# Graph network: four gather buffers in the last stage, coefficients in one piece per partition, a semaphore for each buffer of the first stores

## The edit

Stage C's gathers get four buffers in place of two: the half of `gat` that holds destination rows in stage A is used as well. The gather of group g+4 waits for the turn of group g. Each buffer has a semaphore of its own, and TensorE's loop of the last stage is unrolled by four. `coef_dram` is laid out by group, so that the eight rows of coefficients of a group are one run of 16,000 bytes for each partition, in place of eight of 2,000; this holds for stages B and C. The stores of the first two groups' marks in stage P signal one semaphore for each buffer in place of a common one, and group 2 waits for the store of group 0 alone, group 3 for that of group 1.

```diff
-        coef_dram = dram("coef_dram", [R1, E])
+        coef_dram = dram("coef_dram", [NG * R1 * GE])
...
-        st_first = sem("st_first")
+        st_first = [sem("st_first0"), sem("st_first1")]
...
+        g_m = [sem(f"g_m{b}") for b in range(4)]
...
         def coefs_of(i, r0, n):
-            return coef_dram[r0:r0 + n, bass.ds(i * GE, GE)]
+            return coef_dram[bass.ds(i * (R1 * GE) + r0 * GE, n * GE)]
...
+        def gathered(b):
+            return gat[:, b % 2, b // 2 * TG:b // 2 * TG + TG, :]
...
             def store_runs(i, q):
-                done = st_first if type(i) is int and i < 2 else st_runs[q]
+                done = (st_first if type(i) is int and i < 2 else st_runs)[q]
...
                 if type(i) is int and i == 3:
-                    sp.wait_ge(st_first, 64)
-                    load_edges(0, 0)
-                    load_edges(1, 1)
+                    for half in range(2):
+                        sp.wait_ge(st_first[half], 32)
+                        load_edges(half, half)
...
-                sp.dma_start(coefs_of(i, 0, R1), coeft[:, q, :]).then_inc(st_coef[q], 16)
+                sp.dma_start(coefs_of(i, 0, R1).rearrange("(r e) -> r e", e=GE), coeft[:, q, :]).then_inc(st_coef[q], 16)
...
-            gather_m(tab2, 0, 0, 0, 1)
-            gather_m(tab2, 1, 0, 1, 1)
-            gather_m(tab2, 2, 1, 0, 1)
+            def gather_last(g):
+                q = g % 2
+                pool.wait_ge(m_gT[q], uses(q) + (g // 2 - 1 if g > 3 else 0))
+                for j in range(TG):
+                    pool.indirect_dma_start(
+                        out=gathered(g % 4)[:, j, :], out_offset=None, in_=tab2,
+                        in_offset=bass.IndirectOffsetOnAxis(ap=sidx[:, g, j:j + 1], axis=0),
+                    ).then_inc(g_m[g % 4], 16)
+
+            for g in range(4):
+                gather_last(g)
...
-                    if x_[0] == "I" and ahead3(i, k, q):
-                        gather_m(tab2, *ahead3(i, k, q), 1)
+                    if x_[0] == "I" and i + 4 < NG:
+                        gather_last(i + 4)
...
-                act.dma_start(coefb[:, q, :, :],
+                act.dma_start(coefb[:, q, :, :].rearrange("p b e -> p (b e)"),
                               coefs_of(i, l * B1, B1).partition_broadcast(128)).then_inc(ld_coef[q], 16)
...
-                        pe.wait_ge(g_s[q], (k + 1 + (1 + l) * uses(q)) * 64)
+                        if l:
+                            f, c = four
+                            f, b = (f + 1, c - 4) if c > 3 else (f, c)
+                            pe.wait_ge(g_m[b], (f + 1) * 64)
+                        else:
+                            b = q
+                            pe.wait_ge(g_s[q], (k + 1 + uses(q)) * 64)
                         reuse(pe, m_t if l else m_g, i)
-                        turn_rows(turn_bank, gat[:, q, :, :]).then_inc(m_gT[q], 1)
+                        turn_rows(turn_bank, gathered(b)).then_inc(m_gT[q], 1)
...
-                if l:
-                    each_group(pe, one, 3)
-                else:
-                    each_four(pe, one, 2, 7)
+                each_four(pe, one, 2, 7)
...
                         elif i > 1:
-                            dve.wait_ge(st_first, 64)
+                            dve.wait_ge(st_first[q], 32)
```

More of the change, by code:

```diff
@@ L598, in _, with gather_m @@
             every_group(pass_a)
-            def gather_m(tab, i, k, q, l):
+            def gather_m(tab, i, k, q):
                 pool.wait_ge(slots_ready, 1)
-                reuse(pool, m_gT[q], k + (uses(q) if l else 0))
+                reuse(pool, m_gT[q], k)
                 gather(i, q, 0, tab, sidx, g_s)
@@ L609, in _ @@
             pool.wait_ge(t_x1[1], uses(1))
-            gather_m(tab1, 0, 0, 0, 0)
-            gather_m(tab1, 1, 0, 1, 0)
-            gather_m(tab1, 2, 1, 0, 0)
+            gather_m(tab1, 0, 0, 0)
+            gather_m(tab1, 1, 0, 1)
+            gather_m(tab1, 2, 1, 0)
             def pass_b(i, k, q):
@@ L616, in pass_b @@
                     if x_[0] == "I" and ahead3(i, k, q):
-                        gather_m(tab1, *ahead3(i, k, q), 0)
+                        gather_m(tab1, *ahead3(i, k, q))
             every_group(pass_b)
@@ L971, in _, with messages @@
             each_group(pe, pass_a)
-            def messages(x_, group, l):
+            def messages(x_, group, l, four):
                 if group is None:
@@ L1012, in two_halves, with one @@
                 for x_ in stream("N", 3) + stream("M", B1 + LEAD):
-                    messages(x_, (0, 0, 0), l)
+                    messages(x_, (0, 0, 0), l, (0, 0))
                 for x_ in stream("N", 3):
-                    messages(x_, (1, 0, 1), l)
-                def one(i, k, q, four=None):
+                    messages(x_, (1, 0, 1), l, (0, 1))
+                def one(i, k, q, four):
                     for x_ in order:
@@ L1021, in one @@
                         elif x_[0] in "MN":
-                            messages(x_, message_group(x_[0], i, k, q), l)
+                            messages(x_, message_group(x_[0], i, k, q), l, (four[0], four[1] + 2))
                         elif x_[0] == "U":
                             edge_rows(x_, i, k, q, l)
-                if l:
-                    each_group(pe, one, 3)
-                else:
-                    each_four(pe, one, 2, 7)
+                each_four(pe, one, 2, 7)
             pe.wait_ge(coef_ready, NG)
```

## The program it belongs to

```python
h = relu(_layernorm(x))
x = x + L0(h, Ws, bs, edge_index, edge_type_5)      # mean per relation, 4 x 32 columns
h = relu(_layernorm(x))
x = x + L1(h, edge_index, edge_type_16, ...)

def _rgcn_layer(x, src, dst, et, weight, comp, root, bias):   # twice in L1
    W = einsum('rb,bio->rio', comp, weight)
    m = (x @ W)[src, et]
    m = m * norm[seg][:, None]          # 1 / count of (relation, destination)
    agg = segment_sum(m, dst, num_segments=N)
    return agg + x @ root + bias
```

## The kernel as it stood

| what | before |
|---|---|
| median of 3 executions | 1575.21 us (1570.63 to 1578.38) |
| profiled execution | 1570.59 us, span 1568.8 us |
| granted TensorE clock, mean | 0.873 |
| busy: PE / DVE / ACT / POOL | 1198.3 / 1196.1 / 949.0 / 936.2 us |
| DMA queue q10 | 65,920 packets, 127.25 MB, 26.6% of 16 engines' span |
| DMA queue q1 | 130,844 packets, 110.68 MB, 26.6% of 16 engines' span |
| loads of coefficients | 50, of 2,000 KB each, 12.2 us from issue to landing |

### One profiled run, no edit

One profiled execution on the slowest core, in us unless ns is written; L12 is line 12 of the kernel. 1 busy time (PEld: TensorE's weight loads), 2 busy tenths in 40 slices (PEclk: granted clock), 3 DMA queues, 4 the chain that ended last, 5 costly groups with the idle time before them and its releaser, 6 DMA issues.

```text
span 1568.8 us, 25887 instructions
## 1 busy us (share of the span) xinstructions
PE 1198.3 (76%) x5882; PEld 841.5 (54%) x5882; DVE 1196.1 (76%) x3160; ACT 949.0 (60%) x3701; POOL 936.2 (60%) x713
## 2 busy tenths in 40 slices
PE   2567677677776777777775899999996887888875
PEld 2556566466665666656654565666663343444432
DVE  5588788877778777787775799999996666777774
ACT  2566666588888888888885566666774121212221
POOL 6868678676666764444512644444431677888773
PEclk9688888788788887888787899999998888999997
DMA  4355454355655555555545788888887578788771
GB/s 120 60 111 100 93 99 100 72 145 141 152 141 138 147 145 145 144 136 148 142 126 156 222 265 273 255 274 261 272 270 237 157 219 227 234 235 234 231 231 42
DMA packets 243215, 270.69 MB, mean 173 GB/s; under 512 B 54002, under 2 KB 210666, under 8 KB 243164
## 3 DMA queue, kind: packets, MB, share of 16 engines
q10 hardware_dynamic: 65920, 127.25, 26.6%
q1 hardware_dynamic: 130844, 110.68, 26.6%
q0 software_dynamic: 46400, 32.22, 9.7%
HBM read 191.99 MB, written 77.97 MB: 172 GB/s over the span
## 4 chain that ended last, share of the span: by engine, by line
PE 23%; ACT 21%; DMA 15%; issue 14%; DVE 13%; POOL 9%; SPq 4%; ACTq 1%; DVEq 1%; POOLq 0%
PE bank L990 8%; ACT sq_d L664 7%; DMA xin<-in_x 7%; PE bank L868 5%; PE bank L852 5%; POOL gat L548 5%; POOL out L626 4%; DMA gat<-tab,sidx 4%; DMA mask_dram<-hotb 4%; PE bank L857 3%; ACT ne L673 2%; ACT fd L685 2%; ACT nd L673 2%; ACT sq_e L664 2%; ACT mv_d L657 2%
## 5 line engine op out<-in xcount | busy, mean ns | idle before, releaser
L548 POOL DMA_INDIRECT gat<-tab,sidx x200 | 293.9, 1469 | 285.9 <-PE bank L852 131.0
L990 PE MATMUL bank<-scaled,wt 128*128 128x500 f32 x800 | 396.0, 616 | 17.6 <-DVE scaled L1317 17.6
L852 PE MATMUL bank<-ident,nd 125*128 125x125 f32 x1200 | 228.4, 322 | 187.0 <-DVE nd L1114 168.1
L548 POOL DMA_INDIRECT gat<-in_x,gidx x200 | 251.6, 1258 | 198.2 <-DVE x1e L1276 129.8
L1317 DVE TENSOR_TENSOR scaled<-fe,coefb 128x1000 f32<-128x1000 f32 x200 | 236.9, 1195 | 86.2 <-PE bank L990 72.3
L852 PEld LDWEIGHTS bank<-ident,nd 125*128 125x128 f32 x1200 | 160.0, 165 | 248.8 <-DVE nd L1114 153.9
L664 ACT ACTIVATE sq_d<-bank 125x128 bf16<-125x128 f32 x800 | 208.9, 275 | 123.2 <-PE bank L868 113.3
L990 PEld LDWEIGHTS bank<-scaled,wt 128*128 128x128 f32 x800 | 144.5, 201 | 126.1 <-issue 79.2
L664 ACT ACTIVATE sq_e<-bank 125x128 bf16<-125x128 f32 x300 | 77.4, 268 | 184.3 <-PE bank L857 180.0
L685 ACT ACTIVATE fd<-bank,ln 128x500 f32<-128x500 f32 x200 | 152.4, 762 | 54.3 <-PE bank L852 53.7
L1119 DVE SCALAR_TENSOR_TENSOR zd<-fd 128x500 f32<-128x500 f32 x200 | 134.9, 675 | 55.2 <-ACT fd L685 55.1
(11 more groups left out here) (136 smaller groups left out, 2076.5 us busy)
## 6 DMA issues: line engine op xcount, KB each, us to landing
coefb<-coef_dram ACTq DMA_DIRECT2D x50, 2000.0 KB, 12.2
xin<-in_x ACTq DMA_DIRECT2D x96, 250.0 KB
out<-outr SPq DMA_DIRECT2D x100, 224.0 KB
own_dram<-fo SPq DMA_DIRECT2D x50, 250.0 KB, 7.4
own<-own_dram SPq DMA_DIRECT2D x50, 250.0 KB
tab<-ne SPq DMA_DIRECT2D x50, 224.0 KB
tab<-ye SPq DMA_DIRECT2D x50, 224.0 KB
x_dram<-x1e SPq DMA_DIRECT2D x25, 224.0 KB
```

The costliest lines, as they stand in the source:

```text
L548: pool.indirect_dma_start(out=gat[:, q, j0 + j, :], out_offset=None, in_=tab, in_offset=bass.IndirectOffsetOnAxis(ap=idx[:, i, j:j + 1], a ...
L852: t = nc.tensor.transpose(b[:, j * P:(j + 1) * P], rows[:, j, :], ident[0:P, 0:P])
L990: nc.tensor.matmul(msg_bank[q][:, 0:GE], wt[:, l, 1 + b, :], scaled[:, b % NS, :], start=(b == 0), stop=(b == B1 - 1)).then_inc(m_mm, 1)
```

## Forecast, written ahead of the run

The prediction took GpSimd's issue of gathers and scatters to bound the last stage. From 1575 us it subtracted 17 for four buffers and 7 for the first-stage stall, nothing for larger pieces: 1551 us, range 1536 to 1568.

## Timing with the edit

Run time went down by 1.2%.

| | median of executions | ratio to before, 95% interval |
|---|---|---|
| before | 1576.8 us (4 executions, 1570.63 to 1579.74) | |
| changed kernel | 1556.14 us (4 executions, 1554.32 to 1564.52) | 0.9883 [0.9842, 0.9924] |

The change made the kernel 20.7 us faster; the interval allows 12 to 25 us. The profiled execution of the changed kernel took 1564.52 us and is the longest of its four, that of before took 1570.59 and is the shortest of its four. So the two traces alone differ by 6 us, where the medians differ by 20.7, and single lines that differ by a few microseconds say little.

What follows compares the result with a forecast made beforehand.

Steps and rivals of the forecast that it cites:

- VectorE's single stall of 9.9 us at the third counting group: First stage: group 2 waited for both groups' stores; waiting for group 0 alone removes most of the stall, 7 us gained.
- two blocks of four GpSimd instructions: Last stage: after 1242 us, 20 groups of scatters and 20 of gathers remain in place of 21 and 21, 13 us less.
- short waits of 4 us: Last stage, between first scatter and last gather: GpSimd's short waits, about 4 us, go as well with four buffers.
- seven blocks of GpSimd between a group's gather and its scatter: Last stage with four buffers: a scatter stands seven 6.5 us blocks behind its gather, 45 us for a dependency of 36.
- The tail behind it stays as it is: End of the last stage: the time behind the last gather, which ends near 1506 us, does not change.
- the 17 us forecast for the last stage: Last stage: four buffers end the last gather near 1506 us instead of 1523.2, with the tail unchanged; 17 us gained.
- its way to the other side: Stage before loses 1.5 us in each of 25 groups, last stage's tail another 5; ends near 1590 us; slower 0.06.
- the loads off the chain: Coefficient loads: larger pieces move the same bytes and are off the chain of waits, so nothing is counted for them.
- a gather's rows queue between the pieces: DMA engines: each 16,000-byte piece holds one 0.8 us; a gather's rows, eight per engine, land some 5 us later; slower 0.06.
- The fear that every group of that stage pays: Stage before the last: queued gather rows cost 1.5 us in each of 25 groups; slower 0.06.
- at most 0.8 us on a large piece: Coefficient queue q10: a 1,930-byte packet took 101 ns, so eight times the bytes take at most 0.8 us.

## Afterwards

### Why the prediction was right, and where its sum was off

The forecast was 1551 us, 24 us less than before, in a range of 1536 to 1568. Measured were 1556.14 us and 20.7 us less. Two parts of the change make the gain, and both are shown by a kernel of their own: the semaphore for each buffer of the first stores, which took 8.0 us off alone (ratio 0.994 [0.9912, 0.9967]), and the four gather buffers, which took 6.8 us off alone (0.9947 [0.9923, 0.9972]). Both together, without the third part, were 20.6 us below before, which is more than the sum of 14.8 but within the intervals. The coefficients as one piece for each partition brought nothing. That the whole came within 4 us of the forecast is in part luck: alone the three parts measured 8.0 and 6.8 us less and 2.5 us more, 12.3 together where the forecast had 24, and the rest of the 20.7 lies within the intervals and has no cause shown.

**The first stage: right.** The forecast said that VectorE's single stall of 9.9 us at the third counting group lies on the path to the end and that waiting for the matching store alone gives 7 us back. The trace of the changed kernel has no wait for a stored mask above 1.7 us. With that part alone the kernel took 1569.3 us against 1577.3. In the traces of all five kernels with it the third stage begins at 841.5 us on average, in the three without it at 854.0 us. These 12.5 us are more than the stall; what the rest is was not looked into.

**The last stage, up to the last gather: nearly right.** The forecast counted two blocks of four GpSimd instructions, 13 us, and short waits of 4 us off the way to the last gather, which was to end near 1506 us. In the changed kernel it ended at 1505.2 us (1503.81 + 1.35), 301.8 us after the stage's first gather against 316.4 before (1523.2 - 1206.8): 14.6 us less, where 17 were forecast. The other 3.4 us came from the stage's earlier start. The short waits between the first scatter and the last gather fell from 7.6 us to under 1, more than the 4 counted, but a scatter took 1,348 ns on average in place of 1,272, which took some 6 us back over 80 of them. One step of the working was miscounted: seven blocks of GpSimd between a group's gather and its scatter, 45 us, are what the kernel before has (44.9 to 50.2 us for groups 5 to 22 of its trace); with four buffers there are nine, and the changed kernel shows 53.9 to 61.1 us for the same groups.

**"The tail behind it stays as it is": this step failed.** From the start of the last gather to the last group's first scatter it took 36.9 us before, 48.0 us in the changed kernel, and 42.8 us with the four buffers alone. So of the 17 us forecast for the last stage about 7 to 9 came: 7 by the measured time of the four buffers alone, 9 by the traces (357.1 us on average with four buffers, own rows as before; 366.5 with two). The forecast took the next limit from the kernel before, where TensorE waited 54.2 us for gathers and never for a group's own rows, because their load was issued 13.7 to 18.2 us ahead of its use (groups 5 to 22). In its queue this load stands behind another that waits until the group three back is scattered. The four buffers brought the gathers forward, and with them TensorE's use of the own rows, but not that scatter: the lead fell to 7.8 to 13.2 us, and waiting for own rows became the wait that ended last, 48.9 us in the changed kernel. With the own rows loaded one group earlier and nothing else changed, that wait was gone, the tail was 38.3 us, the last stage 344.6 us instead of 359.3, and the kernel took 1549.7 us, 27.6 us below its own comparison. Up to the last gather, GpSimd's scatters waited 13.3 us for finished rows before and 4.2 in the changed kernel; in the tail it was 18.1 us before and 21.7 in the changed kernel, so a part of what the buffers saved came back there. With the earlier own rows the scatters of the whole stage waited 13.4 us.

About half of the longer tail goes with the larger pieces and not with the buffers: with four buffers it was 42.8 and 39.9 us in the two traces with pieces of 2,000 bytes, 48.0 and 45.6 us in the two with 16,000. A use of own rows that had to wait came 9.8 us after the issue of its load in the changed kernel and 7.2 us after it with the four buffers alone. With two buffers, where nothing waits for own rows, the tail is 37.3 us with the larger pieces and 36.9 and 37.8 without. The forecast had put 5 us for the tail into its way to the other side, for another reason (a gather's rows that queue), and nothing into its sum.

**The larger pieces count for nothing: right in the sum, by effects that the forecast didn't weigh against each other.** It had put the loads off the chain, and named as the way to lose that a gather's rows queue between the pieces and land some 5 us later. That happens, where a gather is issued together with two loads of coefficients, at the start of the third stage: 18.3 to 18.9 us from the first gather to TensorE's turn of its rows in the three traces with larger pieces and both loads at once, 12.0 to 12.8 in the four with smaller ones. With the second load held back until the first gather had landed it was 12.6 us again, and the kernel took 1549.2 us, 25.4 us below its comparison. The fear that every group of that stage pays was wrong: its rest got shorter, 339.5 us on average in those three traces against 346.9 in the four. That the same bytes taking less of the engines' time is the reason is likely and not shown by itself. In 1240 to 1500 us the coefficients' queue moved 40.39 MB in both kernels, in 51.4% of the engines' time before and 41.4% after, which is about 104 ns for each of 20,501 packets and 606 ns for each of 2,844. In the last stage the traces with larger pieces are longer (370.9 against 362.0 and 366.5 us with two buffers, 359.3 and 359.2 against 356.6 and 353.4 with four). With four buffers the tail above goes with it; with two the cause is open. Alone, the part measured 1579.8 us against 1577.3, with an interval from nothing to 7 us slower. The forecast put at most 0.8 us on a large piece; measured were 0.6 us for a packet of 14,200 bytes on average. The terms of its way to the other side add up to 1593.5 us (1551 + 25 x 1.5 + 5), not 1590.

The Trainium skill, "DMA: Bandwidth & Descriptors", section "Queues, rings and completion order", says that each DMA engine goes round-robin between the queue rows that have work for it, and switches only at the end of a packet. The traces agree as far as they reach: the first gather's rows came out 6 us later when the other queue's pieces were eight times larger, and on time when only one load of such pieces was beside them. The traces don't show the order of packets on one engine, so that the turns are taken in this way is not shown here.

Left open: the two kernels with an edit on top of the change (own rows earlier, second load held back) are 7 and 5 us further below before than the changed kernel, with intervals that overlap its own; their traces show the waits gone, the size of the gain is not certain, and the times don't rule out that there is none. The two were not put together in one kernel. Nor is it settled how much of the gain of the earlier own rows is arithmetic that no longer waits, and how much is TensorE's granted clock, 0.95 against 0.91 in the same stretch.

### What to carry to other kernels

Before a buffer is added to take an engine's wait away, read what the engine would wait for next. A load that arrives in time shows no wait at all in the profile, and it takes over when its use moves forward and its issue doesn't. So measure, for each other input, how far ahead of its use the load is issued, and look in the issue order of its queue for what holds it: a load that needs only a free buffer shouldn't stand behind one that waits for a result. And a wait on a semaphore that counts several transfers is a wait for the slowest; at the start of a pipeline, where the second transfer is issued late, one semaphore for each buffer took 8 us off.

### What the runs showed of the hardware that was not expected

Coefficient loads in pieces of 16,000 bytes for each partition landed in 9.5 us and not 12.2 for 2,000 KB, and took a fifth less engine time for the same bytes (41.4% against 51.4% in one stretch); the first rows of a gather of 512-byte rows issued at the same time as two of them were turned 6 to 7 us later (18.3 to 18.9 us behind the issue in place of 12.0 to 12.8). The throughput of a queue and the latency of its neighbour moved in opposite directions, and alone the larger pieces changed the kernel's time by nothing clear of noise (ratio 1.0022 [0.9997, 1.0047]).
